# Halved subtractions in attention and weight tiles at every third unit of an MX feed-forward layer

## The chip, the cores and the metric

One core of one Trainium2 chip. The metric is device time in microseconds (us) of one execution. A profiled execution was read for everything that is said of single instructions. TensorE multiplies matrices, VectorE, ScalarE and GpSimd work on elements, SyncE issues the transfers (its queue is SP in the rows). In the profile TensorE is PE (its weight loads PEld), VectorE is DVE, ScalarE is ACT and GpSimd is POOL.

## The reference

Two layers of gated cross-attention and feed-forward on x of 16 x 256 x 512 values:

```
x = x + tanh(g_xattn[0]) * L0_xattn(layernorm(x), ctx, ctx)      # softmax over q^T k, 512 x 512 per batch
x = x + tanh(g_ffn[0])   * L0_ffn(layernorm(x), gate, up, down)  # inner size 2048
x = x + tanh(g_xattn[1]) * L1_xattn(layernorm(x), ctx, ...)      # a decayed mean of the context
x = x + tanh(g_ffn[1])   * L1_ffn(layernorm(x), fp4 weights)     # inner size 1408
```

In L0_ffn (the MX layer) both operands of each product, activations and weights, are first rounded in blocks of 32 values: a block is divided by its scale (its largest magnitude over 448), rounded to FP8 and multiplied by the scale again. All products are wanted at nearly fp32 precision.

## The kernel before

Every product is computed as three: each operand is split into a high part (a copy in the multiplier's format, made by ScalarE) and a low part (the value less the high part), and high x high, high x low and low x high are summed (`split_matmul`, L113 in the rows).

`attend` goes over the 16 batch items in a pipeline of passes `t`: in one pass it normalises item t, computes the scores of item t-1 and the output of item t-2. GpSimd makes the low parts of K, Q and V in `k_lo`, `q_lo` and `v_lo` (L321 to L333), one subtraction of 128x1024 each. In the same passes the first 24 weight tiles of the MX layer (128x512 each) are rounded, one and two per pass in turn. VectorE scales a tile (`w_values`, L491 to L501), ScalarE makes the rounder from its magnitude, VectorE limits and adds the rounder (`w_round`, L503 to L507), and GpSimd subtracts it again and multiplies by the scale (`w_values`, L335 to L341). TensorE transposes the tile into the bank pT (`turn_w`, L639), ScalarE copies the high part, and VectorE makes the low part (`w_low`, L512). The next tile's transposition waits until this low part is made. Each engine executes its own list in the order in which the loop over t writes it.

`mx_ffn` is a pipeline of units `u`. There are 32 row tiles of x (128 rows each) and 4 chunks of 512 inner features. A unit is one row tile with one chunk: `gate_up` (24 products of 128x512), SiLU on ScalarE (L906), `hidden`, rounding, transposition (`turn_h`) and `down` (12 products) into a bank that sums the chunks of a visit. A visit is a row tile with the chunks done in a row. In the first pass (units 0 to 63) the 32 row tiles are visited with chunks 0 and 1; each is normalised, rounded and transposed (`turn_x`), its two parts are written to memory, and the sum is added to x. In the second pass (units 64 to 127) the tiles come back from memory (`reload`) with chunks 2 and 3. The residual x is loaded into one buffer XR, added to (`add_y`, L1021), and stored before the next is loaded.

In the first pass the weight tiles 24 to 47, for chunks 2 and 3, are rounded on the side: tile 24 + k begins in unit 2k (`w_at`, L734): VectorE's `w_values` at the end of unit u, its `w_round` at the end of u + 1 with GpSimd's end of it (`quantise_back`, L757), TensorE's `turn_w` behind the products of u + 2, ScalarE's `w_high` and VectorE's `w_low` (L1016) at the head of u + 3. The transposes of x and of the weights share the bank pX in turn: each waits until the low part of the one before is made (`pX_free`, L834). What x needs on VectorE falls on even units (rounding, statistics, `add_y`) and odd units (scaling, low part L986). VectorE's list for a unit in the MX layer:

```
w_low(u-3's tile); hidden(u-1); h_low(u-3); h_round(u-1)
even u: x_round, norm_stats, add_y      odd u: x_values, x_low
w_values(tile that begins in u); w_round(tile that began in u-1)
```

`fp4_ffn` is the last stage; the change leaves it as it is.

Of the kernel before, what the change touches and what calls it, by code (L numbers as in the profile page):

```python
# [27 lines left out]
P = 128  # L28
# [103 lines left out]
def attend(nc, io, shared, W):  # L132
# [7 lines left out]
    with ExitStack() as ctx:  # L140
# [85 lines left out]
        def _(sp):  # L226
# [5 lines left out]
            def load_c(n):  # L232
                if n >= 2:
                    sp.wait_ge(klo_ready, n - 1)
                sp.dma_start(C[:, n % 2], c_in[n]).then_inc(c_loaded[n % 2], 16)

            def load_ct(n):
                if n >= 1:
                    sp.wait_ge(vlo_ready, n)
                sp.dma_start(CT[:], ct_in[n]).then_inc(ct_loaded, 16)  # L240
# [27 lines left out]
            for t in range(T_ALL):  # L268

                while next_w < min(NW, w_first(t + 2)):  # L270
                    load_w(next_w)
                    next_w += 1
                if 3 <= t + 2 < B:
                    load_x(t + 2)
                if 1 <= t - 1 < B:
                    load_ct(t - 1)
                if 2 <= t + 2 < B:
                    load_c(t + 2)
                if t == B:
                    sp.wait_ge(klo_ready, B)  # L280
# [15 lines left out]
        def _(pool):  # L296
# [24 lines left out]
            def k_lo(n):  # L321
                h = n % 2
                pool.wait_ge(khi_ready, n + 1)
                pool.tensor_tensor(Kp[1][:, h], C[:, h], Kp[0][:, h].bitcast(F32), ALU.subtract).then_inc(klo_ready, 1)

            def q_lo(n):
                pool.wait_ge(qhi_ready, n + 1)
                pool.tensor_tensor(Qp[1][:], Q[:], Qp[0][:].bitcast(F32), ALU.subtract).then_inc(qlo_ready, 1)

            def v_lo(n):  # L330
                h = n % 2
                pool.wait_ge(vhi_ready, n + 1)
# [27 lines left out]
        def _(act):  # L360
# [11 lines left out]
            def norm(n, t):  # L372
                h = n % 2
                act.wait_ge(shift_ready, n + 1)
                if n:
                    act.wait_ge(qlo_ready, n)
# [74 lines left out]
        def _(dve):  # L451
# [137 lines left out]
        def _(pe):  # L589
# [10 lines left out]
            def scores(n):  # L600
                h = n % 2
                pe.wait_ge(klo_ready, n + 1)
                pe.wait_ge(qlo_ready, n + 1)
# [19 lines left out]
            def out(n):  # L623
                h = n % 2
                pe.wait_ge(vlo_ready, n + 1)
# [53 lines left out]
def mx_ffn(nc, io, shared, Ws):  # L679
# [6 lines left out]
    NV = 2 * NT  # L686
    NU = 2 * NV
    HALF = NU // 2
# [3 lines left out]
    with ExitStack() as ctx:  # L692
# [18 lines left out]
        xe_loaded, xr_loaded, xr_stored = m.sems("xe_loaded", 2), m.sem("xr_loaded"), m.sem("xr_stored")  # L711
# [19 lines left out]
        def rows(v):  # L731
            return slice(v % NT * P, (v % NT + 1) * P)
# [33 lines left out]
        def _(sp):  # L766
# [23 lines left out]
            def reload(v):  # L790
                sp.wait_ge(gu_ready, 2 * (v - 2) + 2)
                sp.wait_ge(xt_stored[v % 2], 16 * NT)
                for part in (0, 1):
                    sp.dma_start(XT[part][:, v % 2].bitcast(F32), shared["xT"][part][v % NT].rearrange("p (k i) -> p k i", i=P))\
# [13 lines left out]
            for u in range(first, last):  # L808
# [16 lines left out]
        @block.tensor  # L825
        def _(pe):
            user = []
# [23 lines left out]
            def gate_up(u):  # L851
                v, c = u // 2, u % 2
                W = Ws[u // HALF]
                if c == 0 and v < NT:
                    pe.wait_ge(x_hi, v + 1)
                    pe.wait_ge(x_lo, v + 1)
                elif c == 0:
                    pe.wait_ge(xt_loaded[v % 2], 32 * ((v - NT) // 2 + 1))
                if u in (HALF, HALF + 1):
                    pe.wait_ge(w_hi, (c + 1) * CHUNK_TILES)  # L860
                    pe.wait_ge(w_lo, (c + 1) * CHUNK_TILES)
                if u >= 2:
                    pe.wait_ge(h_ready, u - 1)
                for out, at in ((pG[u % 2], 0), (pU[u % 2], 512)):
                    for k in range(DB):
                        mm = split_matmul(pe, out[:], [x[:, v % 2, k] for x in XT],
                                          [w[:, c, k, at:at + 512] for w in W], k == 0, k == DB - 1)
# [8 lines left out]
            def down(u):  # L876
                v, c = u // 2, u % 2
                W = Ws[u // HALF]
# [22 lines left out]
        def _(act):  # L901
# [28 lines left out]
            def x_high(v):  # L930
                act.wait_ge(x_turned, v + 1)
                if v >= 2:
                    act.wait_ge(gu_ready, 2 * (v - 2) + 2)
# [33 lines left out]
        def _(dve):  # L967
# [50 lines left out]
            def add_y(v):  # L1018
                dve.wait_ge(down_done, 2 * v + 2)
                dve.wait_ge(xr_loaded, 16 * (v + 1))  # L1020
                dve.scalar_tensor_tensor(out=XR[:], in0=pY[v % 2][:], scalar=gates[:, 2:3],  # L1021
                                         in1=XR[:], op0=ALU.mult, op1=ALU.add).then_inc(y_added, 1)

            for u in range(first, last):
# [8 lines left out]
                if u % 2 == 0:  # L1033
# [636 lines left out]
```

## Time and profile before

| | us |
|---|---|
| median of 3 runs (2377.14 to 2379.37) | 2379.23 |
| the profiled execution, all | 2377.43 |
| its span, first to last instruction | 2375.6 |

Busy in the span: TensorE 2100.5 us (88%), VectorE 1672.9 (70%), GpSimd 769.0 (32%), ScalarE 712.5 (30%). Attention ends at about 343 us; the MX layer's first pass lies between there and about 1037 us, its second between there and about 1625; the FP4 layer follows. A share of busy time is an average over these stages. In the lists of instructions the first number is the start, the second the duration; a bracket at the end of a line gives the idle time of the engine ahead of it and who ended it. In windows the length is followed by the busy time and the count of PE, PEld, DVE, ACT and POOL, and these by the granted clock of TensorE, the DMA share and GB/s.

### The profile page before, as it was taken

The numbers are of one execution on the slowest core, as the hardware profiler recorded it, in microseconds if no ns is written. First come the engines' busy times: TensorE is split into PE (matmuls) and PEld (weight loads), VectorE is DVE, ScalarE is ACT, GpSimd is POOL, SyncE is SP. The second block draws the span as 40 slices with busy tenths as digits, with TensorE's granted clock in tenths as the row PEclk, the third lists the DMA queues.
The fourth block names the chain that finished last, engine by engine and source line by source line (L and its number), as shares of the span: only waits on it lengthen the run. The fifth ranks groups of instructions, "written<-read, shape, count | busy, mean of one in ns | idle before, by whom it ended". The sixth has DMA issues, their size and how long they took to land. (4 is left out here: it accounts for less than half of the span.)

```text
span 2375.6 us, 26899 instructions
## 1 busy us (share of the span) xinstructions
PE 2100.5 (88%) x9270; PEld 1680.3 (71%) x9270; DVE 1672.9 (70%) x2875; ACT 712.5 (30%) x1247; POOL 769.0 (32%) x759
## 2 busy tenths in 40 slices
PE   4686857888888989999999999992889999999998
PEld 3565645667767768888888888881668778877876
DVE  6988847888888888854455445445878678767753
ACT  5565622222222223221112112210432332232232
POOL 4666614455455444422222222222421101101100
PEclk9888978999999999999999999996999999999999
DMA  3334321222222122122111111112201100110100
GB/s 133 129 127 161 108 76 49 67 71 73 70 71 76 67 67 76 65 69 62 62 54 63 62 54 62 63 45 77 81 22 45 44 19 27 45 36 9 35 18 18
DMA packets 87619, 151.96 MB, mean 64 GB/s; under 512 B 8243, under 2 KB 20659, under 8 KB 87492
## 3 DMA queue, kind: packets, MB, share of 16 engines
q1 hardware_dynamic: 87492, 150.36, 19.1%
q8 instruction: 69, 1.13, 0.2%
q14 instruction: 58, 0.48, 0.1%
HBM read 99.96 MB, written 50.36 MB: 63 GB/s over the span
## 5 line engine op out<-in xcount | busy, mean ns | idle before, releaser
L761 POOL TENSOR_TENSOR h_quantised<-h_quantised,h_rounders 128x512 f32<-128x512 f32 x128 | 149.2, 1166 | 705.3 <-DVE h_quantised L755 705.3
L992 DVE TENSOR_TENSOR h_quantised<-h_quantised,pUp 128x512 f32<-128x512 f32 x128 | 87.7, 685 | 293.8 <-ACT h_quantised L906 293.8
L1366 DVE SCALAR_TENSOR_TENSOR h<-p3R,gate_scales,h 128x512 f32<-128x512 f32 x264 | 197.7, 749 | 38.3 <-ACT h L1468 30.5
L113 PE MATMUL pGate<-mx_w_hi,xT_hi 128*128 128x512 f32 x512 | 213.6, 417 | 6.5 <-DVE xT_lo L986 3.9
L113 PE MATMUL pY<-mx_w_hi,hT_hi 128*128 128x512 f32 x512 | 213.1, 416 | 1.6 <-DVE hT_lo L1001 1.6
L113 PE MATMUL pGate<-mx_w_lo,xT_hi 128*128 128x512 f32 x512 | 210.3, 411 | 0.0
L113 PE MATMUL pGate<-mx_w_hi,xT_lo 128*128 128x512 f32 x512 | 209.7, 410 | 0.0
L113 PE MATMUL pY<-mx_w_hi,hT_lo 128*128 128x512 f32 x512 | 202.3, 395 | 0.0
L113 PE MATMUL pUp<-mx_w_hi,xT_hi 128*128 128x512 f32 x512 | 202.2, 395 | 0.0
L113 PE MATMUL pUp<-mx_w_lo,xT_hi 128*128 128x512 f32 x512 | 202.2, 395 | 0.0
L113 PE MATMUL pUp<-mx_w_hi,xT_lo 128*128 128x512 f32 x512 | 202.2, 395 | 0.0
L113 PE MATMUL pY<-mx_w_lo,hT_hi 128*128 128x512 f32 x512 | 202.1, 395 | 0.0
L906 ACT ACTIVATE h_quantised<-pGate 128x512 f32<-128x512 f32 x128 | 75.9, 593 | 372.4 <-PE pHT L831 370.7
L1534 PE MATMUL p3R<-x3T_hi,fp_w_hi 128*128 128x512 f32 x352 | 140.6, 399 | 11.7 <-ACT h L1468 9.0
L763 POOL TENSOR_TENSOR h_quantised<-h_quantised,h_scales 128x512 f32<-128x512 f32 x128 | 144.6, 1129 | 10.0
L113 PE MATMUL p3U<-x3T_hi,fp_w_hi 128*128 128x512 f32 x352 | 141.2, 401 | 5.6 <-DVE h L1373 5.5
L1373 DVE TENSOR_TENSOR h<-h,p3U 128x512 f32<-128x512 f32 x88 | 60.0, 682 | 119.9 <-PE p3U L113 119.8
L912 ACT ACTIVATE hT_hi<-pHT 128x512 fp32r<-128x512 f32 x128 | 76.6, 599 | 224.9 <-PE pY L113 224.9
L113 PE MATMUL p3U<-x3T_lo,fp_w_hi 128*128 128x512 f32 x352 | 140.6, 399 | 0.0
L113 PE MATMUL p3U<-x3T_hi,fp_up_down_w_lo 128*128 128x512 f32 x352 | 140.3, 399 | 0.0
L113 PE MATMUL p3Y<-fp_w_hi,h_lo 128*128 128x512 f32 x352 | 139.0, 395 | 0.0
L1534 PE MATMUL p3R<-x3T_lo,fp_w_hi 128*128 128x512 f32 x352 | 138.9, 395 | 0.0
(185 smaller groups left out, 4982.9 us busy)
## 6 DMA issues: line engine op xcount, KB each, us to landing
w_tiles<-in_w_tiles SPq DMA_DIRECT2D x48, 256.0 KB, 3.0
x_tiles<-in_x SPq DMA_DIRECT2D x16, 512.0 KB, 3.9
ctx_tiles<-in_ctx SPq DMA_DIRECT2D x16, 512.0 KB, 4.9
ctx_transposed<-in_ctxT SPq DMA_DIRECT2D x16, 512.0 KB, 4.9
x_after_attention<-x_tiles SPq DMA_DIRECT2D x16, 512.0 KB, 3.0
x_quantised<-x_after_attention SPq DMA_DIRECT2D x32, 256.0 KB, 2.7
x_residual<-x_after_attention SPq DMA_DIRECT2D x32, 256.0 KB, 2.7
x_quantisedT_hi<-xT_hi SPq DMA_DIRECT2D x32, 256.0 KB, 2.0
```

The source lines that it names most:

```text
L113: mm = pe.matmul(out, stationary[a], moving[b], start=first and n == 0, stop=last and n == 2)
L761: pool.tensor_tensor(V_, V_, A_, ALU.subtract).then_inc(sub, 1)
L763: pool.tensor_tensor(Vb, Vb, scale.unsqueeze(2).to_broadcast([P, NS, BLOCK]), ALU.mult).then_inc(deq, 1)
L906: act.activation(V[:, u % 2], pG[u % 2][:], ACT.Silu).then_inc(silu_ready, 1)
L912: act.activation(HT[0][:], pH[:].rearrange("p (k i) -> p k i", i=P), ACT.Copy).then_inc(h_hi, 1)
L992: dve.tensor_tensor(V_, V_, pU[u % 2][:], ALU.mult).then_inc(h_ready, 1)
L1366: dve.scalar_tensor_tensor(out=H[:, h], in0=ring(b * DB + g)[:], scalar=gate_s[:, b * DB + g:b * DB + g + 1], in1=H[:, h], op0=ALU.mult, o ...
L1373: dve.tensor_tensor(H[:, h], H[:, h], pU[:], ALU.mult).then_inc(h_ready, 1)
L1534: mm = pe.matmul(ring(b * DB + g)[:], gate_w(0, g, b, 0), XT[part][:, slot, g], start=part == 0, stop=part == 1)
```

## The change

In attention k_lo, q_lo and v_lo issue two subtractions of 128x512 in place of one of 128x1024, and those who wait for them count two. The subtraction of the rounder moves from GpSimd's `w_values` to the end of VectorE's `w_round`.

In the MX layer the 24 weight tiles begin in units 0, 3, 6, 9, 12, 15, 19 and so on to 72, and the last is done in unit 75. The second pass visits row tiles 0 to 15 with chunk 2 alone, 16 to 31 with chunks 2 and 3, and then 0 to 15 with chunk 3 alone, so that chunk 3 is first used in unit 81: 128 units as before, in 80 visits instead of 64, and 16 row tiles pass through memory once more. In the second pass the residual uses the two buffers XE in turn instead of XR, with a load issued two visits ahead.

```diff
@@ -321,21 +321,22 @@
             def k_lo(n):
                 h = n % 2
                 pool.wait_ge(khi_ready, n + 1)
-                pool.tensor_tensor(Kp[1][:, h], C[:, h], Kp[0][:, h].bitcast(F32), ALU.subtract).then_inc(klo_ready, 1)
+                for k in range(ST):
+                    pool.tensor_tensor(Kp[1][:, h, k], C[:, h, k], Kp[0][:, h, k].bitcast(F32), ALU.subtract).then_inc(klo_ready, 1)
 
             def q_lo(n):
                 pool.wait_ge(qhi_ready, n + 1)
-                pool.tensor_tensor(Qp[1][:], Q[:], Qp[0][:].bitcast(F32), ALU.subtract).then_inc(qlo_ready, 1)
+                for k in range(ST):
+                    pool.tensor_tensor(Qp[1][:, k], Q[:, k], Qp[0][:, k].bitcast(F32), ALU.subtract).then_inc(qlo_ready, 1)
 
             def v_lo(n):
                 h = n % 2
                 pool.wait_ge(vhi_ready, n + 1)
-                pool.tensor_tensor(Vp[1][:, h], CT[:], Vp[0][:, h].bitcast(F32), ALU.subtract).then_inc(vlo_ready, 1)
+                for half in (slice(0, 2), slice(2, 4)):
+                    pool.tensor_tensor(Vp[1][:, h, half], CT[:, half], Vp[0][:, h, half].bitcast(F32), ALU.subtract).then_inc(vlo_ready, 1)
...
             def w_values(i):
                 w = L[:, i % NL]
-                pool.wait_ge(w_front, i + 1)
-                pool.tensor_tensor(w, w, A[:, i % 2], ALU.subtract).then_inc(w_sub, 1)
...
                 dve.tensor_scalar(A[:, i % 2], A[:, i % 2], ROUNDER_MIN, None, ALU.max).then_inc(w_max_ready, 1)
                 dve.wait_ge(w_max_ready, i + 1)
                 dve.tensor_tensor(L[:, i % NL], L[:, i % NL], A[:, i % 2], ALU.add).then_inc(w_front, 1)
+                dve.wait_ge(w_front, i + 1)
+                dve.tensor_tensor(L[:, i % NL], L[:, i % NL], A[:, i % 2], ALU.subtract).then_inc(w_sub, 1)
...
-    NV = 2 * NT
-    NU = 2 * NV
-    HALF = NU // 2
+    EARLY = NT // 2
+    visits = [(t, (0, 1)) for t in range(NT)]
+    visits += [(t, (2,)) for t in range(EARLY)] + [(t, (2, 3)) for t in range(EARLY, NT)] + [(t, (3,)) for t in range(EARLY)]
+    NV = len(visits)
+    units = [(v, c) for v, (_, chunks) in enumerate(visits) for c in chunks]
+    NU = len(units)
+    first_unit = [units.index((v, chunks[0])) for v, (_, chunks) in enumerate(visits)]
+    last_unit = [units.index((v, chunks[-1])) for v, (_, chunks) in enumerate(visits)]
+    visit_ending = {u: v for v, u in enumerate(last_unit)}
+    source_visit = [max((w for w in range(v) if visits[w][0] == t), default=None) for v, (t, _) in enumerate(visits)]
+    final_visit = [all(w <= v for w in range(NV) if visits[w][0] == t) for v, (t, _) in enumerate(visits)]
...
+        def residual(v):
+            return XR[:] if v < NT else XE[:, v % 2]
...
+        W_SPAN = first_unit[NT + EARLY] - 4
+        w_base = {i: (i - FIRST_W) * W_SPAN // (LAST_W - FIRST_W) for i in range(FIRST_W, LAST_W)}
+        w_tile_at = {u: i for i, u in w_base.items()}
 
         def w_at(u, lag):
 
-            i = FIRST_W + (u - lag) // 2
-            return i if (u - lag) % 2 == 0 and FIRST_W <= i < LAST_W else None
+            return w_tile_at.get(u - lag)
...
             def load_residual(v):
-                if v:
-                    sp.wait_ge(xr_stored, 16 * v)
+                if 1 <= v < NT:
+                    sp.wait_ge(xr_stored[(v - 1) % 2], times(v - 1))
+                elif v >= NT + 2:
+                    sp.wait_ge(xr_stored[v % 2], times(v - 2))
+                elif v >= NT:
+                    sp.wait_ge(x_turned, NT)
+                if v >= NT:
+                    sp.wait_ge(xr_stored[source_visit[v] % 2], times(source_visit[v]))
                 source = shared["x1"] if v < NT else shared["xm"]
-                sp.dma_start(XR[:], source[rows(v), :]).then_inc(xr_loaded, 16)
+                sp.dma_start(residual(v), source[rows(visits[v][0]), :]).then_inc(xr_loaded[v % 2], 16)
 
             def store_residual(v):
                 sp.wait_ge(y_added, v + 1)
-                target = shared["xm"] if v < NT else shared["x2"]
-                sp.dma_start(target[rows(v), :], XR[:]).then_inc(xr_stored, 16)
+                target = shared["x2"] if final_visit[v] else shared["xm"]
+                sp.dma_start(target[rows(visits[v][0]), :], residual(v)).then_inc(xr_stored[v % 2], 16)
...
             def reload(v):
-                sp.wait_ge(gu_ready, 2 * (v - 2) + 2)
+                sp.wait_ge(gu_ready, last_unit[v - 2] + 1)
...
-                if u % 2 == 0:
-                    if NT <= u // 2 + 1 < NV:
-                        reload(u // 2 + 1)
-                    if 0 <= (u - 6) // 2 < NV:
-                        store_residual((u - 6) // 2)
-                        if (u - 6) // 2 + 1 < NV:
-                            load_residual((u - 6) // 2 + 1)
-                    i = w_at(u, 2)
-                    if i is not None and i + NL < LAST_W:
-                        load_w(i + NL)
-            sp.wait_ge(xr_stored, 16 * NV)
+                v = visit_ending.get(u - 1)
+                if v is not None and NT <= v + 2 < NV:
+                    reload(v + 2)
+                v = visit_ending.get(u - 5)
+                if v is not None:
+                    store_residual(v)
+                    if v >= NT - 2 and v + 2 < NV:
+                        load_residual(v + 2)
+                    if v + 1 < NT:
+                        load_residual(v + 1)
+                i = w_at(u, 2)
+                if i is not None and i + NL < LAST_W:
+                    load_w(i + NL)
+            for parity in (0, 1):
+                sp.wait_ge(xr_stored[parity], times(NV - 2 + (NV + parity) % 2))
...
             def gate_up(u):
-                v, c = u // 2, u % 2
-                W = Ws[u // HALF]
-                if c == 0 and v < NT:
+                v, c = units[u]
+                W = Ws[c // 2]
+                if u == first_unit[v] and v < NT:
...
-                if u in (HALF, HALF + 1):
-                    pe.wait_ge(w_hi, (c + 1) * CHUNK_TILES)
-                    pe.wait_ge(w_lo, (c + 1) * CHUNK_TILES)
+                if c >= 2 and c not in seen:
+                    seen.add(c)
+                    pe.wait_ge(w_hi, (c - 1) * CHUNK_TILES)
+                    pe.wait_ge(w_lo, (c - 1) * CHUNK_TILES)
...
             def down(u):
...
-                if c == 0 and v >= 2:
+                if u == first_unit[v] and v >= 2:
                     pe.wait_ge(y_added, v - 1)
                 for k in range(KB):
-                    mm = split_matmul(pe, pY[v % 2][:], [h[:, k] for h in HT], [w[:, c, k, 1024:1536] for w in W],
-                                      c == 0 and k == 0, c == 1 and k == KB - 1)
+                    mm = split_matmul(pe, pY[v % 2][:], [h[:, k] for h in HT], [w[:, c % 2, k, 1024:1536] for w in W],
+                                      u == first_unit[v] and k == 0, u == last_unit[v] and k == KB - 1)
...
             def add_y(v):
-                dve.wait_ge(down_done, 2 * v + 2)
-                dve.wait_ge(xr_loaded, 16 * (v + 1))
-                dve.scalar_tensor_tensor(out=XR[:], in0=pY[v % 2][:], scalar=gates[:, 2:3],
-                                         in1=XR[:], op0=ALU.mult, op1=ALU.add).then_inc(y_added, 1)
+                dve.wait_ge(down_done, last_unit[v] + 1)
+                dve.wait_ge(xr_loaded[v % 2], times(v))
+                dve.scalar_tensor_tensor(out=residual(v), in0=pY[v % 2][:], scalar=gates[:, 2:3],
+                                         in1=residual(v), op0=ALU.mult, op1=ALU.add).then_inc(y_added, 1)
...
-                    if 0 <= (u - 6) // 2 < NV:
-                        add_y((u - 6) // 2)
...
+                if u - 5 in visit_ending:
+                    add_y(visit_ending[u - 5])
```

## Rows read from the trace of the kernel before

**Rows 1.** The span in 40 equal slices: busy tenths of two engines
```profile
PE   4686857888888989999999999992889999999998
...
DVE  6988847888888888854455445445878678767753
```

**Rows 2.** Waits, 0 to 340 us (in total, times, longest one)
```profile
PE pWeightsT L647 <- DVE mx_w_lo L512: 79.8, 8, 10.2
```

**Rows 3.** Groups by line, 0 to 340 us (busy us, mean ns, idle)
```profile
L501 DVE TENSOR_TENSOR w_tiles<-w_tiles,w_scale_inverses 128x512 f32<-128x512 f32 x24 | 48.2, 2006 | 0.8
...
L338 POOL TENSOR_TENSOR w_tiles<-w_tiles,w_rounders 128x512 f32<-128x512 f32 x24 | 27.9, 1161 | 44.7 <-DVE w_tiles L507 44.7
```

**Rows 4.** In order of time, 140 to 180 us, VectorE (start, duration)
```profile
167.86 2.55 DVE L501 TENSOR_TENSOR w_tiles<-w_tiles,w_scale_inverses 128x512 f32<-128x512 f32 x1
...
178.04 2.77 DVE L507 TENSOR_TENSOR w_tiles<-w_tiles,w_rounders 128x512 f32<-128x512 f32 x1
```

**Rows 5.** The same stretch, GpSimd
```profile
167.46 2.40 POOL L328 TENSOR_TENSOR q_lo<-q,q_hi 128x1024 fp32r<-128x1024 f32 x1 [3.27 <-ACT q_hi L384]
...
177.82 2.45 POOL L324 TENSOR_TENSOR k_lo<-ctx_tiles,k_hi 128x1024 fp32r<-128x1024 f32 x1
```

**Rows 6.** Busy time by engine in two windows of two units
```profile
602.20:624.50 22.30, 18.81 (x82) 14.89 (x81) 19.66 (x35) 6.35 (x12) 10.89 (x12) 0.92 0.22 72
964.60:982.70 18.10, 18.10 (x85) 14.68 (x84) 14.88 (x26) 5.26 (x10) 8.16 (x10) 1.00 0.22 73
```

**Rows 7.** In order of time, ScalarE: the silu of units 1, 47 and 63
```profile
380.72 0.58 ACT L906 ACTIVATE h_quantised<-pGate 128x512 f32<-128x512 f32 x1
...
891.75 0.60 ACT L906 ACTIVATE h_quantised<-pGate 128x512 f32<-128x512 f32 x1 [0.59 <-PE pHT L831]
...
1036.63 0.60 ACT L906 ACTIVATE h_quantised<-pGate 128x512 f32<-128x512 f32 x1 [4.90 <-PE pHT L831]
```

**Rows 8.** Waits, 500 to 900 us
```profile
PE pXT L831 <- DVE mx_w_lo L1016: 48.9, 18, 3.5
```

**Rows 9.** In order of time, 600 to 617 us, VectorE: a tile's parts
```profile
604.55 1.05 DVE L744 TENSOR_SCALAR h_scales<-h_scales 128x16 f32<-128x16 f32 x1
...
611.66 0.67 DVE L742 TENSOR_REDUCE w_scales<-w_tiles 128x16 f32<-128x512 f32 x1
612.37 0.96 DVE L744 TENSOR_SCALAR w_scales<-w_scales 128x16 f32<-128x16 f32 x1
...
616.01 0.69 DVE L1016 TENSOR_TENSOR mx_w_lo<-pXT,mx_w_hi 128x512 fp32r<-128x512 f32 x1 [1.67 <-ACT mx_w_hi L946]
```

**Rows 10.** In order of time, 964 to 983 us, VectorE: units without a tile
```profile
966.70 0.18 DVE L744 TENSOR_SCALAR h_scales<-h_scales 128x16 f32<-128x16 f32 x1
...
972.33 0.75 DVE L1021 SCALAR_TENSOR_TENSOR x_residual<-pY,tanh_gates,x_residual 128x512 f32<-128x512 f32 x1
...
981.98 0.68 DVE L986 TENSOR_TENSOR xT_lo<-pXT,xT_hi 128x512 fp32r<-128x512 f32 x1
```

**Rows 11.** The same stretch, GpSimd
```profile
972.34 1.16 POOL L761 TENSOR_TENSOR x_quantised<-x_quantised,x_rounders 128x512 f32<-128x512 f32 x1
```

**Rows 12.** In order of time, 974 to 985 us, TensorE
```profile
976.00 0.60 PE L831 MATMUL pXT<-identity,x_quantised 128*128 128x128 f32 x4
...
981.81 0.39 PE L113 MATMUL pUp<-mx_w_hi,xT_lo 128*128 128x512 f32 x1
982.04 0.60 PE L831 MATMUL pHT<-identity,h_quantised 128*128 128x128 f32 x4
```

**Rows 13.** In order of time, 618 to 622 us, TensorE behind a wait
```profile
619.60 0.63 PE L113 MATMUL pGate<-mx_w_lo,xT_hi 128*128 128x512 f32 x1
```

**Rows 14.** In order of time, 1200 to 1225 us, SyncE's queue
```profile
1212.86 0.32 SPq L794 DMA_DIRECT2D xT_hi<-x_quantisedT_hi  x1
...
1221.12 0.32 SPq L776 DMA_DIRECT2D x_residual<-x_after_half_ffn  x1
```

**Rows 15.** In order of time, VectorE at the end of the MX layer
```profile
1621.58 0.75 DVE L1021 SCALAR_TENSOR_TENSOR x_residual<-pY,tanh_gates,x_residual 128x512 f32<-128x512 f32 x1 [4.64 <-DMA x_residual<-x_after_half_ffn]
```

More of the change, by code:

```diff
@@ L233, in load_c @@
                 if n >= 2:
-                    sp.wait_ge(klo_ready, n - 1)
+                    sp.wait_ge(klo_ready, (n - 1) * ST)
                 sp.dma_start(C[:, n % 2], c_in[n]).then_inc(c_loaded[n % 2], 16)
@@ L238, in load_ct @@
                 if n >= 1:
-                    sp.wait_ge(vlo_ready, n)
+                    sp.wait_ge(vlo_ready, n * 2)
                 sp.dma_start(CT[:], ct_in[n]).then_inc(ct_loaded, 16)
@@ L279, in _ @@
                 if t == B:
-                    sp.wait_ge(klo_ready, B)
+                    sp.wait_ge(klo_ready, B * ST)
                     const(WoutT, io["W_outT"].rearrange("(e p) n -> p e n", p=P), projections_loaded)
@@ L375, in norm @@
                 if n:
-                    act.wait_ge(qlo_ready, n)
+                    act.wait_ge(qlo_ready, n * ST)
                 act.activation(Q[:, t], X[:, n % NX, t], ACT.Identity, bias=shift[:, h, t:t + 1],
@@ L601, in scores @@
                 h = n % 2
-                pe.wait_ge(klo_ready, n + 1)
-                pe.wait_ge(qlo_ready, n + 1)
+                pe.wait_ge(klo_ready, (n + 1) * ST)
+                pe.wait_ge(qlo_ready, (n + 1) * ST)
                 for e in range(DB):
@@ L624, in out @@
                 h = n % 2
-                pe.wait_ge(vlo_ready, n + 1)
+                pe.wait_ge(vlo_ready, (n + 1) * 2)
                 for e in range(DB):
@@ L709, in mx_ffn @@
         pH, pX = m.psum("pHT"), m.psum("pXT")
-        xe_loaded, xr_loaded, xr_stored = m.sems("xe_loaded", 2), m.sem("xr_loaded"), m.sem("xr_stored")
+        xe_loaded, xr_loaded, xr_stored = m.sems("xe_loaded", 2), m.sems("xr_loaded", 2), m.sems("xr_stored", 2)
         xt_loaded, xt_stored = m.sems("xt_loaded", 2), m.sems("xt_stored", 2)
@@ L729, in mx_ffn, with rows, times @@
         first, last = -4, NU + 6
-        def rows(v):
-            return slice(v % NT * P, (v % NT + 1) * P)
+        def rows(t):
+            return slice(t * P, (t + 1) * P)
+        def residual(v):
+            return XR[:] if v < NT else XE[:, v % 2]
+        def times(v):
+            return 16 * (v // 2 + 1)
+        W_SPAN = first_unit[NT + EARLY] - 4
+        w_base = {i: (i - FIRST_W) * W_SPAN // (LAST_W - FIRST_W) for i in range(FIRST_W, LAST_W)}
+        w_tile_at = {u: i for i, u in w_base.items()}
         def w_at(u, lag):
-            i = FIRST_W + (u - lag) // 2
-            return i if (u - lag) % 2 == 0 and FIRST_W <= i < LAST_W else None
+            return w_tile_at.get(u - lag)
         def quantise_front(dve, order, n, V_, scale, inverse):
@@ L790, in reload @@
             def reload(v):
-                sp.wait_ge(gu_ready, 2 * (v - 2) + 2)
+                sp.wait_ge(gu_ready, last_unit[v - 2] + 1)
                 sp.wait_ge(xt_stored[v % 2], 16 * NT)
                 for part in (0, 1):
-                    sp.dma_start(XT[part][:, v % 2].bitcast(F32), shared["xT"][part][v % NT].rearrange("p (k i) -> p k i", i=P))\
+                    sp.dma_start(XT[part][:, v % 2].bitcast(F32), shared["xT"][part][visits[v][0]].rearrange("p (k i) -> p k i", i=P))\
                         .then_inc(xt_loaded[v % 2], 16)
@@ L812, in _ @@
                     spill((u + 1) // 2)
-                if u % 2 == 0:
-                    if NT <= u // 2 + 1 < NV:
-                        reload(u // 2 + 1)
-                    if 0 <= (u - 6) // 2 < NV:
-                        store_residual((u - 6) // 2)
-                        if (u - 6) // 2 + 1 < NV:
-                            load_residual((u - 6) // 2 + 1)
-                    i = w_at(u, 2)
-                    if i is not None and i + NL < LAST_W:
-                        load_w(i + NL)
-            sp.wait_ge(xr_stored, 16 * NV)
+                v = visit_ending.get(u - 1)
[13 more added lines that the diff above has]
+                sp.wait_ge(xr_stored[parity], times(NV - 2 + (NV + parity) % 2))
         @block.tensor
         def _(pe):
-            user = []
+            user, seen = [], set()
             def turn(target, source, turned):
@@ L866, in gate_up @@
                         mm = split_matmul(pe, out[:], [x[:, v % 2, k] for x in XT],
-                                          [w[:, c, k, at:at + 512] for w in W], k == 0, k == DB - 1)
+                                          [w[:, c % 2, k, at:at + 512] for w in W], k == 0, k == DB - 1)
                 mm.then_inc(gu_ready, 1)
@@ L876, in down @@
             def down(u):
-                v, c = u // 2, u % 2
-                W = Ws[u // HALF]
+                v, c = units[u]
+                W = Ws[c // 2]
                 pe.wait_ge(h_hi, u + 1)
                 pe.wait_ge(h_lo, u + 1)
-                if c == 0 and v >= 2:
+                if u == first_unit[v] and v >= 2:
                     pe.wait_ge(y_added, v - 1)
                 for k in range(KB):
-                    mm = split_matmul(pe, pY[v % 2][:], [h[:, k] for h in HT], [w[:, c, k, 1024:1536] for w in W],
-                                      c == 0 and k == 0, c == 1 and k == KB - 1)
+                    mm = split_matmul(pe, pY[v % 2][:], [h[:, k] for h in HT], [w[:, c % 2, k, 1024:1536] for w in W],
+                                      u == first_unit[v] and k == 0, u == last_unit[v] and k == KB - 1)
                 mm.then_inc(down_done, 1)
@@ L932, in x_high @@
                 if v >= 2:
-                    act.wait_ge(gu_ready, 2 * (v - 2) + 2)
+                    act.wait_ge(gu_ready, last_unit[v - 2] + 1)
                     act.wait_ge(xt_stored[v % 2], 32 * (v // 2))
```

2 lines of the change are left out of this document (1 added, 1 removed).

## The prediction

> **What bounds the kernel now.** I read the span in slices first, then the waits of a stage, then its instructions in order of time. A slice is 59.4 us. In slices 16 to 27, nearly all in the MX layer's second pass, and from slice 31 to 39, the FP4 layer, TensorE is busy for nine tenths and more [rows 1]. The change takes no product away, so what can be won lies in the two stages in front: attention and the first MX pass.
>
> In attention the waits name the bound: eight times, once in two passes over t, TensorE waits some 10 us for VectorE's L512 [rows 2]. VectorE is late there because of single instructions far above their own length: the multiplication L501 takes 2.01 us in the mean over its 24 [rows 3], where the same shape takes 0.69 us elsewhere. The order of time shows with whom it collides. One L501 starts at 167.86 and ends at 170.41; GpSimd's q_lo runs from 167.46 to 169.86 [rows 4, 5]. So VectorE gets through 0.55 us after GpSimd's instruction ends, which is about its own work. The addition L507 at 178.04 stands in the same way behind k_lo [rows 4, 5].
>
> In the first MX pass two units with a weight tile take 22.2 us: from unit 1 to unit 47 there are 511.0 us for 23 pairs; from there to unit 63, without tiles, 144.9 us for 8 pairs, 18.1 each [rows 7]. Without a tile TensorE is busy throughout and VectorE for 14.9 of 18.1 us; with one VectorE is busy for 19.7 of 22.3 us, and TensorE is not full [rows 6]. TensorE then waits for VectorE's L1016, 48.9 us in 18 waits [rows 8]. So 23 pairs are bound by VectorE, 8 by TensorE.
>
> **The change, part by part.**
>
> *Halves (attention).* A waiting VectorE instruction should get in after the first half, about 1.2 us sooner. That is nearly always so for the first tile of a pass, against q_lo: 15 passes (in the first nothing collides), 15 x 1.2 = 18.0 us. For the second tile of every other pass, against v_lo and k_lo, L507 saves one half of k_lo, 1.2 us, but L497 or the new subtraction will meet another half; I take 0.7 x 8 = 5.6 us. The scores wait for k_lo and q_lo; q_lo ends some 0.7 us later than now, while TensorE is still at its wait of 10 us in one pass and in the output products in the other, so this costs nothing. 32 more GpSimd instructions for K and Q, and 16 for V, have together the length of the old ones.
>
> *The subtraction moved (attention).* GpSimd loses 24 of 1.16 us [rows 3], which sit beside other work. VectorE gains 24 of the length of an addition of this shape, 0.69 us less the overlap with the next, 0.61: 14.6 us, all on the path that TensorE waits for; queued behind it are L512 and so the scores. What comes back is in the second tile's 0.7: GpSimd ends the tile before sooner. The Trainium skill (Perfetto Trace Analysis, section Optimizing Scalar/DVE Operations) says that moving work between these two engines may not help, as they share a port; by it those 5.6 us would not come, and attention would save 3 us, not 9. No row shows which.
>
> Sum for attention: 14.6 - 18.0 - 5.6 = -9 us. Bounds: +15, if no half lets VectorE in; below, L501 loses all that it has over 0.69, 24 x 1.31 = 31.5, and L507 in the eight passes 8 x 2.08 = 16.6 [rows 3, 4], less 14.6: -33. I take -9, from the rows of single collisions.
>
> *Tiles spread (first MX pass).* Now 24 tiles stand in 48 units, one in two, always starting in an even unit. After it they start at 0, 3, 6, 9, 12, 15, 19 and so on: 20 in units 0 to 60 and 4 behind, where VectorE has room. In a pair bound by VectorE one tile takes: front (L742 to L748, 611.66 to 614.26) 2.6 us, of which 0.8 is the collision of L744, 0.96 against 0.18; the rounding, L753 and L755, 0.28 + 0.69 less the overlap, 0.9; the low part L1016, 0.6, and 1.67 us waiting for ScalarE ahead of it; and 0.9 that GpSimd's end of the tile costs the next h_scales, 1.05 against 0.18 [rows 9, 10]. That is 6.7 us, and leaves 22.2 - 6.7 = 15.5 for two units without a tile.
>
> With a distance of 3 the wait of 1.67 goes for a tile that starts in an even unit: ScalarE's w_high no longer stands behind a w_absolute that waits for the end of VectorE's unit. Such a tile costs 5.0. A tile that starts in an odd unit loses the collision of L744 (GpSimd is idle then), but its rounding falls at the end of an even unit, behind the residual addition at 972.33, while GpSimd ends x from 972.34 on in two instructions [rows 10, 11]: some 1.3 us of collisions. And its turn_w stands in an odd unit, behind turn_x, in the same PSUM bank: TensorE is ready for it at 982.04, but x_low runs until 982.66 [rows 10, 12], and then the transposes (0.6), ScalarE's high part (0.6) and the signals come before VectorE has its low part: a new wait of 1.5 us. Such a tile costs 0.6 + 1.8 + 0.9 + 1.3 + 0.9 + 1.5 = 7.0.
>
> VectorE's path for units 1 to 63: 31 x 15.5 + 10 x 5.0 + 10 x 7.0 = 601 us. TensorE's: 31 x 18.1 + 20 x 0.6 = 573 us. So VectorE still binds, by little. That holds if it may run late in a tile's first unit (10.9 us of work against 8.8) and catch up in the next two. turn_x tolerates a delay of some 1.4 us: GpSimd's two instructions for x, 1.16 and 1.05 from 972.34 on, end at 974.6, and TensorE takes x up at 976.0 [rows 11, 12]. If nothing is caught up, unit by unit the longer of the two engines gives 629 us. I take 605, near the first since the surplus of 2 us in a unit is little more than what is tolerated: 655.9 - 605 = -51 us. The bounds are 573 and 629.
>
> *Second pass.* Four tiles' transposes move behind unit 63, where TensorE is full: +2 us. 16 more visits bring 16 additions of 0.75 us on VectorE, 16 residual loads, 16 stores and 32 reloads on SP. VectorE is busy for four to five tenths of this pass [rows 1], so the additions are hidden. SP's list, now one in two units, comes once a unit for 32 units: from reload to residual load it takes 1212.86 to 1221.44, 8.6 us [rows 14], with the wait for the store in it; a unit is 8.8 us. What queues behind that wait is the next reload, and gate_up needs it a unit and a down later, some 12 us after it is due, so a delay of up to 8 us is hidden. The PSUM bank of the output is reused after two units, not four; the addition ends 6.2 us after a unit's start, and the next down is due at 9.4. At the end two residual buffers in turn let the last load go before the last but one store, and most of the last addition's wait of 4.64 us [rows 15] goes: -2 us.
>
> Sum: -9 - 51 + 2 - 2 = -60 us. The profiled execution took 2377.4 us in all (span 2375.6), the median of the runs 2379.2, 1.8 more. So 2317 by the profiled one, **2319 us** as a median.
>
> **Rivals.**
> *TensorE binds the first pass.* The collisions are counted from moments when VectorE is late; if it is early, several fall away. For it: VectorE idles for 3 us in a pair without a tile [rows 6]. Against it: the odd tiles' wait comes from x_low, not from a collision. Then 573: 2379 - 83 - 9 = 2287, and 2263 with attention at -33. Chance 0.18.
> *No slack is shared, no half lets in.* 629 and +15: 2379 - 27 + 15 = 2367; with attention at -9, 2343. The second half starts right behind the first on GpSimd, and nothing in the rows shows who comes first. Chance 0.14 for 2340 to 2372.
> *The clock (slower).* Place: TensorE at the odd tiles' turn_w. After the waits at turn_x it runs products of 0.63 us, the lower level of 1.2 GHz, where 0.39 is usual [rows 12, 13], and the pair's mean clock is 0.92 [rows 6]. Neighbouring products start some 0.2 us further apart there, so a unit of 36 costs 7 us more. From 9 of the 62 units on the gain is gone; with ten, one for every odd tile, 2319 + 70 = 2389. Against it: today's waits are over twice as long, and only about 8 products follow at this level. Chance 0.04.
> *The change does nothing that counts*, both gains cancelling: 2375 to 2384. Chance 0.02.
>
> **How the numbers follow.** The forecast (2300 to 2340) has 0.62. A measurement can tell about 0.2%, 5 us, from no change. Slower: 0.04 from the clock. Same: 0.02, and 0.01 of the unshared slack: 0.03. Faster: 0.93. The range leaves out the outer half of the first two rivals: **2283 to 2352**.
>
> **What would show it.** L501 near 1.3 us in the mean and L507 under 1.0; TensorE's wait for L512 still some 9 us. The distance from unit 1 to unit 63 at 605 us; pairs of units near 19.5, in a pattern of 19 units; L1016 waiting for ScalarE only in tiles with an odd start. The second pass at 8.83 us a unit with no wait for DMA. Wrong would be: waits of SP or of TensorE for reloads behind unit 64, a mean clock below 0.95 between 500 and 900 us, or attention longer than now.

## The result and the profile after

The changed kernel took 2383.4 us against 2378.2 for the kernel before (medians of 16 runs each), a ratio of 1.002 with an interval of 1.0012 to 1.0028: not 60 us faster, but 5 us slower. One of the 16 runs of the changed kernel took 3505 us at a granted clock of 0.557 and is left out of the ratio. The profiled execution took 2383.25 us (span 2381.5).

The stages, by the start of ScalarE's silu in single units of the two profiles (and by the first load of the FP4 layer):

| us | before | after |
|---|---|---|
| start to unit 0 (attention) | 372.2 | 368.8 |
| unit 1 to 63 (first MX pass) | 655.9 | 657.4 |
| unit 63 to 127 (second pass) | 565.5 | 566.6 |
| unit 127 to the FP4 layer's first load | 22.6 | 26.2 |
| from there to the end | 750.8 | 754.0 |

From unit 0 to unit 1 it is 8.5 us in both. The last row is code that the change leaves alone; in the twelve profiles below it lies between 751.3 and 754.0 us, so a difference of 3 us there says nothing. The four rows above it add up to +2.8 us: about half of what the changed profile is longer lies in the last row and is not explained here. The forecast of -51 us for the first pass has become +1.5.

In attention the single collisions are cut to half and less, as forecast, but a new row stands among them. Groups by line, 0 to 340 us (busy us, mean ns, idle), VectorE, against [rows 3]:

```profile
L502 DVE TENSOR_TENSOR w_tiles<-w_tiles,w_scale_inverses 128x512 f32<-128x512 f32 x24 | 32.9, 1371 | 0.8
...
L510 DVE TENSOR_TENSOR w_tiles<-w_tiles,w_rounders 128x512 f32<-128x512 f32 x24 | 24.5, 1023 | 0.8
```

L502 is the old L501, 1.37 us instead of 2.01. L510 is the moved subtraction: 1.02 us in the mean, where this shape takes 0.69 when it meets nobody. In order of time, VectorE, then GpSimd, the stretch that answers to [rows 4, 5]:

```profile
166.73 1.45 DVE L502 TENSOR_TENSOR w_tiles<-w_tiles,w_scale_inverses 128x512 f32<-128x512 f32 x1
...
172.38 1.18 DVE L498 TENSOR_SCALAR w_scales<-w_scales 128x16 f32<-128x16 f32 x1
...
177.61 1.67 DVE L510 TENSOR_TENSOR w_tiles<-w_tiles,w_rounders 128x512 f32<-128x512 f32 x1
```

```profile
166.33 3.00 POOL L330 TENSOR_TENSOR q_lo<-q,q_hi 128x512 fp32r<-128x512 f32 x2 [4.72 <-ACT q_hi L385]
...
177.02 3.41 POOL L325 TENSOR_TENSOR k_lo<-ctx_tiles,k_hi 128x512 fp32r<-128x512 f32 x2 [2.24 <-ACT k_hi L371]
```

L502 gets in between the two halves of q_lo, after 1.45 us instead of 2.55, and q_lo as a whole lasts 0.6 us longer. But where L507 stood behind k_lo, the new L510 stands now, and L498, which took 0.2 us, waits for a half of v_lo.

In the first MX pass six units take 64.8 us, two tiles among them, where three pairs with a tile each took 66.6 (22.2 each) in the kernel before. VectorE is busy for less (54.9 us, against 59.0 in three such pairs), and waits more. Busy time by engine in this window (PE, PEld, DVE, ACT, POOL, then the clock):

```profile
654.90:719.70 64.80, 58.42 (x261) 46.81 (x261) 54.90 (x92) 18.11 (x31) 29.77 (x34) 0.95 0.20 69
```

In order of time, three views of the same stretch. VectorE:

```profile
668.86 0.69 DVE L1024 TENSOR_TENSOR h_quantised<-h_quantised,pUp 128x512 f32<-128x512 f32 x1 [1.18 <-ACT h_quantised L938]
...
716.85 0.68 DVE L1018 TENSOR_TENSOR xT_lo<-pXT,xT_hi 128x512 fp32r<-128x512 f32 x1
720.83 0.69 DVE L1048 TENSOR_TENSOR mx_w_lo<-pXT,mx_w_hi 128x512 fp32r<-128x512 f32 x1 [3.30 <-ACT mx_w_hi L978]
```

ScalarE:

```profile
667.71 0.63 ACT L974 ACTIVATE w_rounders<-w_tiles 128x512 bf16<-128x512 f32 x1 [7.17 <-DVE w_tiles L769]
668.25 0.58 ACT L938 ACTIVATE h_quantised<-pGate 128x512 f32<-128x512 f32 x1
...
719.72 0.60 ACT L938 ACTIVATE h_quantised<-pGate 128x512 f32<-128x512 f32 x1 [2.12 <-PE pHT L862]
720.21 0.59 ACT L978 ACTIVATE mx_w_hi<-pXT 128x512 fp32r<-128x512 f32 x1
```

TensorE:

```profile
717.68 1.09 PE L862 MATMUL pXT<-identity,w_tiles 128*128 128x128 f32 x4 [3.71 <-DVE xT_lo L1018]
718.56 1.06 PE L862 MATMUL pHT<-identity,h_quantised 128*128 128x128 f32 x4
```

Two chains are to be read here. **Chain 1**, once per tile: at 667.71 ScalarE has waited 7.17 us for VectorE's front of the tile, since w_absolute stands at the end of its list for the unit; the silu of the next unit stands behind it, and VectorE, which has just finished, waits 1.18 us for that silu. **Chain 2**, once per tile that begins in an odd unit: x_low ends at 717.5, then turn_w (1.09 us where 0.60 is usual; the granted clock from 717.6 to 719.7 is 0.50, the level of 1.2 GHz), then turn_h, then silu, which waits for turn_h since it writes the buffer that turn_h reads, then w_high, then at 720.83 w_low. VectorE idles for 3.30 us (2.4 to 3.3 in most odd tiles), TensorE for 3.71.

At the end of the MX layer, VectorE in order of time, against [rows 15]:

```profile
1617.69 0.69 DVE L1033 TENSOR_TENSOR hT_lo<-pHT,hT_hi 128x512 fp32r<-128x512 f32 x1 [3.90 <-ACT hT_hi L944]
1618.30 1.40 DVE L1053 SCALAR_TENSOR_TENSOR x_quantised<-pY,tanh_gates,x_quantised 128x512 f32<-128x512 f32 x2
1624.27 0.75 DVE L1053 SCALAR_TENSOR_TENSOR x_quantised<-pY,tanh_gates,x_quantised 128x512 f32<-128x512 f32 x1 [4.56 <-DMA x_quantised<-x_after_half_ffn]
```

And TensorE in the same stretch, the down product of unit 127:

```profile
1619.19 0.47 PE L113 MATMUL pY<-mx_w_hi,hT_hi 128*128 128x512 f32 x1 [2.22 <-DVE x_quantised L1053]
```

The two additions that run at 1618.30 are those of units 125 and 126. The products of unit 125 had ended at about 1611.7, but its addition stands behind h_low of unit 127 on VectorE's list. Two things hang on this addition. The down product of unit 127 takes the bank that it frees, and waits 2.22 us for it; that product ends at 1622.2. And the last residual load takes the buffer of unit 125, so it is issued only when the sum of that unit is stored, in SP's list:

```profile
1621.09 0.32 SPq L803 DMA_DIRECT2D x_quantised<-x_after_half_ffn  x1
```

The load ends last: the wait of 4.56 us for it at 1624.27 is as long as before.

### The profile page after: what moved, and what is told of

It is laid out like the page before. It is cut to its first block and busy times, and to the rows that moved or that the text cites. A ratio compares the mean times of both kernels' runs of the same rounds, so it can differ in the third digit from the quotient of the medians.

```text
span 2381.5 us, 27124 instructions
## 1 busy us (share of the span) xinstructions
PE 2111.2 (89%) x9270; PEld 1689.1 (71%) x9270; DVE 1695.2 (71%) x2915; ACT 714.9 (30%) x1247; POOL 754.7 (32%) x783
## 5 line engine op out<-in xcount | busy, mean ns | idle before, releaser
L113 PE MATMUL pY<-mx_w_hi,hT_hi 128*128 128x512 f32 x512 | 220.4, 430 | 3.2 <-DVE x_quantised L1053 3.2
L113 PE MATMUL pGate<-mx_w_hi,xT_hi 128*128 128x512 f32 x512 | 207.1, 405 | 7.0 <-DVE xT_lo L1018 3.9
L113 PE MATMUL pY<-mx_w_lo,hT_hi 128*128 128x512 f32 x512 | 208.5, 407 | 0.0
L113 PE MATMUL pY<-mx_w_hi,hT_lo 128*128 128x512 f32 x512 | 208.4, 407 | 0.0
L113 PE MATMUL pGate<-mx_w_lo,xT_hi 128*128 128x512 f32 x512 | 204.0, 399 | 0.0
L113 PE MATMUL pGate<-mx_w_hi,xT_lo 128*128 128x512 f32 x512 | 203.9, 398 | 0.0
L113 PE MATMUL p3Y<-fp_up_down_w_lo,h_hi 128*128 128x512 f32 x352 | 139.0, 395 | 0.0
```

The source lines that it names most:

```text
L113: mm = pe.matmul(out, stationary[a], moving[b], start=first and n == 0, stop=last and n == 2)
```

## The experiments

Theory A: the first pass gains nothing because of the two chains. Theory B: VectorE's own work and its collisions with GpSimd set the pace, and a wait that is taken away comes back elsewhere. Times are medians; each ratio is against runs of the kernel before that were taken beside them.

**Attention alone.** The parts of the diff in attention, with the MX layer as before.

> The attention part of the change alone, the MX layer as before. Theory A (the attention part is worth what the trace of the changed kernel shows, the MX layer beginning 3.4 us earlier): 3 to 4 us less than before, about 2375, and the silu of unit 0 at about 369 us. The prediction's own figure would be 9 us less, 2369, with unit 0 at 363. If the attention part were a loss that only looks like a gain because something else starts earlier: 2378 or more.

2376.4 us, ratio 0.999 (0.9981 to 1.0), the silu of unit 0 at 369.6 us. It is worth 1.1 us by the medians, with an interval that reaches no change, and 2.6 by unit 0: neither the forecast 9 nor a loss. Which of its two parts failed is asked below.

**The kernel before, w_absolute later.**

```diff
                 if 0 <= u - 1 < NU:
                     h_absolute(u - 1)
+                if w_at(u, 1) is not None:
+                    w_absolute(w_at(u, 1))
...
-                if w_at(u, 0) is not None:
-                    w_absolute(w_at(u, 0))
```

> The kernel before, with ScalarE's w_absolute moved behind h_absolute of the next unit, and nothing else. Theory A (a tile costs the 1.67 us that VectorE waits for ScalarE, because silu and w_high stand behind a w_absolute that waits for VectorE): a pair of units goes from 22.2 to about 20.5 us, 23 pairs, 38 us less, about 2340. Theory B (VectorE's own work and its collisions with GpSimd set the pair): no change, 2378.

2337.1 us, ratio 0.983 (0.9814 to 0.9847). From unit 1 to unit 63 it took 613.5 us, 42 less than before; a pair with a tile takes 20.4 us. So chain 1 was in the kernel before too, as the wait ahead of w_low, and theory B falls. Waits, 500 to 850 us, all that VectorE has left:

```profile
DVE mean_var L975 <- DVE ln_stats L972: 2.7, 17, 0.2
DVE x_residual L1021 <- issue: 0.3, 1, 0.3
```

**The changed kernel, odd tiles turned one unit later.**

```diff
+        w_turn_at = {u + 2 + u % 2: i for i, u in w_base.items()}
...
-                if w_at(u, 2) is not None:
-                    turn_w(w_at(u, 2))
+                if w_turn_at.get(u) is not None:
+                    turn_w(w_turn_at.get(u))
```

(and the same for the load behind it, and with `u - 1` for w_high and w_low)

> The changed kernel, with the transposition of the tiles that begin in an odd unit one unit later, so that no turn_w stands behind a turn_x in the same unit. Theory A (in the odd tiles a chain from x_low over turn_w, turn_h and silu to w_low holds VectorE for 4.1 us and TensorE for 3.7 us and the low clock behind it): TensorE's wait for x_low of 3.7 us at turn_w is gone, and six units take some 62 us in place of 64.8, since a wait for ScalarE of about 1.7 us as in the kernel before takes its place; 25 us less, about 2358. Theory B: no change, 2383, the wait merely moves to another instruction.

2363.4 us, ratio 0.9941 (0.9924 to 0.9957): 20 us less than the changed kernel, 18 of them in units 1 to 63 (639.5). Waits, 500 to 850 us:

```profile
PE pXT L863 <- DVE mx_w_lo L1049: 15.3, 4, 3.8
DVE mx_w_lo L1049 <- ACT mx_w_hi L979: 14.9, 9, 1.9
```

TensorE's wait for x_low and the wait of 3.3 us are gone, and one of at most 1.9 us, chain 1 as the kernel before has it, stands at nearly twice as many tiles: as expected, somewhat less than the chain's size. In sum the waits at w_low are even the same in this stretch, 14.9 us against 14.8 in the changed kernel; what is less are the waits behind the chain (0.2 us at hT_lo in place of 3.8, 1.7 at h_rounders in place of 4.8).

**The changed kernel, w_absolute later.** The edit of the second run, on the changed kernel.

> The changed kernel, with ScalarE's w_absolute moved behind h_absolute of the next unit. Theory A: VectorE's waits of 1.2 us for silu behind each tile's w_absolute go, 20 tiles, 24 us less, about 2359; the odd tiles' chain stays. Theory B: no change, 2383.

2356.5 us, ratio 0.9916 (0.99 to 0.9933), 27 us less than the changed kernel; units 1 to 63 in 630.5. Waits, 500 to 850 us:

```profile
PE pXT L862 <- DVE xT_lo L1018: 18.3, 5, 3.7
...
DVE mx_w_lo L1048 <- ACT mx_w_hi L978: 15.6, 7, 3.3
...
DVE h_quantised L1024 <- ACT h_quantised L938: 1.6, 2, 1.0
```

The waits for silu are down from 13.4 us to 1.6. Chain 2 is left as it was, 3.3 and 3.7 us long. So the two chains are separate, and each was worth some 20 to 27 us.

**Both.**

> The changed kernel with both: the odd tiles' transposition one unit later and ScalarE's w_absolute behind h_absolute of the next unit. Theory A: with both chains gone the step of the prediction that counted VectorE's own work is left: 31 x 15.5 + 10 x 5.0 + 10 x 5.5 = 585 us between the silu of unit 1 and of unit 63, TensorE 573; some 590 measured, and 2316 in all. Theory C (even so nothing of VectorE's slack in one unit serves another): about 615 us, 2341.

2330.2 us, ratio 0.9796 (0.978 to 0.9812), units 1 to 63 in 604.5 us: 53 less than the changed kernel, about the sum of the two (18 and 27) and some more. It lies between the two theories, 590 and 615. The waits that VectorE has left between 500 and 850 us are of many kinds (4.7 us at w_low, 4.2 for silu, 3.4 at h_rounders); what the 14 us above 590 are was not tried by itself, and the next run bears on it.

**Tiles in even units, w_absolute later.**

```diff
-        w_base = {i: (i - FIRST_W) * W_SPAN // (LAST_W - FIRST_W) for i in range(FIRST_W, LAST_W)}
+        w_base = {i: (i - FIRST_W) * W_SPAN // 2 // (LAST_W - FIRST_W) * 2 for i in range(FIRST_W, LAST_W)}
```

> The changed kernel with tiles that begin in even units alone, two or four units apart, and w_absolute moved. Theory A: a pair with a tile takes 20.4 us as in the kernel before with w_absolute moved, a pair without one 18.1: 20 x 20.4 + 11 x 18.1 = 607 us between units 1 and 63, about 2333 in all. If slack is shared between neighbouring pairs, up to 15 us less.

2320.8 us, ratio 0.9761 (0.9745 to 0.9777), units 1 to 63 in 592.7, 14 us under 607: so some of the slack is shared between neighbouring pairs.

**The changed kernel at the old spacing.**

```diff
+        w_base = {i: (i - FIRST_W) * 2 for i in range(FIRST_W, LAST_W)}
```

> The changed kernel with the tiles at every second unit as before: what is left of the change are attention and the other visits of the second pass. Units 1 to 63 take 656 us as before. Theory A (the second pass costs only in its tail, where the last residual loads are chained behind additions that stand behind h_low): 64 units of 8.83 us, then 3 to 4 us more than before between the silu of unit 127 and the first load of the FP4 layer; 2380 in all. If the 16 additional visits cost time themselves: units 63 to 127 take over 570 us.

2379.0 us, ratio 1.0007 (0.9997 to 1.0016); 655.3, 565.5 and then 26.2 us to the FP4 layer. So 16 more visits cost nothing in the second pass itself, and 3.6 us in the tail.

**Tiles in even units, w_absolute where it was.** The edit above without the other.

> The changed kernel with tiles that begin in even units alone, w_absolute where it was. Theory A: a pair with a tile takes 22.2 us as before, one without 18.1: 20 x 22.2 + 11 x 18.1 = 643 us between units 1 and 63, 14 us less than the changed kernel, about 2369. The prediction's own step (a distance of more than two takes away the wait for ScalarE, a tile costs 5.0) would give 31 x 15.5 + 20 x 5.0 = 581 for VectorE, 590 for both engines, about 2316.

2352.4 us, ratio 0.9893 (0.9877 to 0.991), units 1 to 63 in 628.1. That is 15 us better than expected, about what the run above gained by shared slack, but 38 us from the 590 that follow from the prediction's step. Taking w_absolute away from there is worth 35 us (592.7) at the same places of the tiles: the step is wrong, and this is its size here.

**The tail.**

```diff
+                if u > NU and u - 5 in visit_ending:
+                    add_y(visit_ending[u - 5])
                 if 0 <= u - 3 < NU:
                     h_low(u - 3)
```

> The run with even tiles and w_absolute moved (2320.8 us), and in the last units of the MX layer the residual addition ahead of h_low. Theory A (in the tail the additions of units 125 and 126 stand on VectorE behind the low parts of units 127 and 128 to come, so the last residual load goes late): 22.5 to 23.5 us between the silu of unit 127 and the first load of the FP4 layer in place of 25.9, 2.5 us less in all, about 2318. If the last load is bound by the transfer itself: 2320.8 again.

2317.6 us, ratio 0.9739 (0.9723 to 0.9755); the tail 23.0 us in place of 25.9, as expected. In this profile the last addition waits for TensorE's last product and no longer for the load, so it was the order of VectorE's list. The size is less sure: with this tail unchanged, seven profiles show 24.5 to 26.2 us, and in the last run below, with the edit, it is 23.6 and the last addition waits for its load again (2.87 us).

**Halves alone and the move alone.** The kernel before with one of the two attention edits each.

> The kernel before with the halves alone; the rounder's subtraction stays on GpSimd. The prediction's step: 18.0 + 5.6 = 23.6 us less, 2354.5. Theory A (the whole attention part is worth 2.6 us less by the silu of unit 0 in nine profiles, so with 14.6 for the moved subtraction the halves are worth 17): the silu of unit 0 at about 355 us, 2361 in all. Theory D (halves take away half of a collision, but TensorE's scores at the low clock and not VectorE alone set the two passes): 5 us less or little more, unit 0 at 367 or later.

> The kernel before with the moved subtraction alone; k_lo, q_lo and v_lo undivided. The prediction's step: 14.6 us more, 2393, the silu of unit 0 at 387 us. Theory D: less than that, since GpSimd's tile ends sooner and other collisions move: 5 us more, 2383.

The halves: 2353.9 us, ratio 0.9891 (0.9875 to 0.9908), unit 0 at 346.4: the prediction's figure, not theory A's 2361. The move: 2402.5 us, ratio 1.0095 (1.0078 to 1.0112), unit 0 at 398.0: 23.7 us more than before, above both figures. Groups by line, 0 to 345 us, of the halves, then of the move:

```profile
L504 DVE TENSOR_TENSOR w_tiles<-w_tiles,w_scale_inverses 128x512 f32<-128x512 f32 x24 | 31.8, 1325 | 0.8
L510 DVE TENSOR_TENSOR w_tiles<-w_tiles,w_rounders 128x512 f32<-128x512 f32 x24 | 24.3, 1014 | 0.8
```

```profile
L499 DVE TENSOR_TENSOR w_tiles<-w_tiles,w_scale_inverses 128x512 f32<-128x512 f32 x24 | 44.0, 1832 | 0.8
...
L507 DVE TENSOR_TENSOR w_tiles<-w_tiles,w_rounders 128x512 f32<-128x512 f32 x24 | 33.4, 1390 | 0.8
...
L495 DVE TENSOR_SCALAR w_scales<-w_scales 128x16 f32<-128x16 f32 x24 | 19.3, 804 | 0.8
L505 DVE TENSOR_TENSOR w_tiles<-w_tiles,w_rounders 128x512 f32<-128x512 f32 x24 | 16.6, 692 | 0.8
...
L503 DVE TENSOR_SCALAR w_rounders<-w_rounders 128x512 bf16<-128x512 bf16 x24 | 8.2, 343 | 1.4 <-ACT w_rounders L412 1.4
```

The same lines in the kernel before, beside L501 of [rows 3]:

```profile
L507 DVE TENSOR_TENSOR w_tiles<-w_tiles,w_rounders 128x512 f32<-128x512 f32 x24 | 31.2, 1299 | 0.8
...
L505 DVE TENSOR_SCALAR w_rounders<-w_rounders 128x512 bf16<-128x512 bf16 x24 | 14.5, 604 | 1.4 <-ACT w_rounders L414 1.4
...
L497 DVE TENSOR_SCALAR w_scales<-w_scales 128x16 f32<-128x16 f32 x24 | 4.7, 194 | 0.8
```

With the halves the multiplication and the addition lose 16.4 and 6.9 us, together 23.3. With the move L507 is the new subtraction, 1.39 us each and 33.4 in all, while L505, the addition that stood behind k_lo before, is down to 0.69: this collision moved to the new instruction, and the two together cost 18.8 us more than the addition alone. A second one is new. GpSimd's end of a tile is one instruction shorter, so v_lo starts sooner, and in seven tiles the tiny scaling L495 now stands behind all of it (VectorE, then GpSimd, in order of time):

```profile
188.92 2.29 DVE L495 TENSOR_SCALAR w_scales<-w_scales 128x16 f32<-128x16 f32 x1
```

```profile
188.78 2.40 POOL L333 TENSOR_TENSOR vT_lo<-ctx_transposed,vT_hi 128x1024 fp32r<-128x1024 f32 x1
```

That costs 14.6 us, and L503 and L499 give 6.3 and 4.2 back. The sum is +22.9 for 23.7 measured. Theory D falls: VectorE's list does set the two passes, and the two edits nearly cancel.

**All that helped.** Halves with the subtraction left on GpSimd, even tiles, w_absolute later, the tail.

> Everything that helped: the halves with the rounder's subtraction left on GpSimd, tiles in even units up to 72 with chunk 3 deferred, w_absolute moved, the tail's additions moved. Theory A (the parts lie in different stages and add up): 2317.6 - 24 = 2294, with the silu of unit 0 at about 346 us and 593 us between units 1 and 63. If attention's gain is given back at the start of the MX layer: over 2305.

2292.4 us, ratio 0.9636 (0.962 to 0.9652): faster than both kernels, 85 us less than the one before, and where the parts add up to. Unit 0 at 346.4, units 1 to 63 in 593.1. The span in slices, against [rows 1]:

```profile
PE   4787758999999999999999999973899999999997
...
DVE  6888838999999999766454545547977767867853
```

In the first pass now both engines are busy for nine tenths and more.

## Why the prediction was wrong

**The step that failed** is "With a distance of 3 the wait of 1.67 goes for a tile that starts in an even unit". I took the wait to belong to w_low, and looked only at who stands ahead of w_high on ScalarE. What stands behind w_absolute there is first the silu of the next unit, and every unit needs that. At a distance of 2 VectorE meets the wait at w_low, at a distance of 3 at the product with silu: 1.18 us in place of 1.67, for all tiles. Moving w_absolute away was worth 27 us in the first pass of the changed kernel, 35 with even tiles and 42 in the kernel before. Of the forecast gain of this step, 1.67 us a tile, 0.49 came.

**A term that was mis-sized**: the new wait of 1.5 us in odd tiles. It was seen at its place, but the chain was cut short: turn_h and silu stand between turn_w and w_high, and TensorE runs the two transpositions at its low level. It measures 3.30 us in the six units shown, and 0.8 more behind it at hT_lo; turning the odd tiles one unit later made the first pass 18 us shorter. Of six units, forecast at 58.5 us on VectorE (three pairs of 15.5, a tile of 5.0, one of 7.0), 64.8 came: 2.4 by two waits for silu, 1.8 by the longer chain, 0.8 behind it, and smaller ones at h_rounders (0.85) and in a collision of L769 (0.6). With both chains gone the pass took 604.5 us. That this is the forecast's 605 is luck: 605 had ten waits of 1.5 us for chain 2 in it.

**Attention**: the halves were forecast at 23.6 us and gave 25.0. The moved subtraction was forecast at 14.6 and cost 23.7. The step that failed there is "What comes back is in the second tile's 0.7: GpSimd ends the tile before sooner": that GpSimd is sooner did give 10.5 us back at L503 and L499, but it also brings v_lo onto the scaling L495, which costs 14.6, and the new subtraction with the addition costs 18.8. The Trainium skill (Perfetto Trace Analysis, section Optimizing Scalar/DVE Operations), by which the move may not help, was the better guide on the move. That the 3 us reckoned by it fit (in the profiles with both edits unit 0 begins 0.7 to 3.4 us earlier, 368.8 to 371.5 against 372.2) is luck: the 5.6 us that were not to come did come with the halves, and the move cost more than its 14.6.

**Second pass**: +2 forecast, +1.1 measured; the list of SP, the additions and the reloads are hidden as said. **Tail**: -2 forecast, +3.6 measured (+1.9 to +3.6 in the profiles with this tail). I looked at the load and its buffer, not at what stands ahead of the addition whose sum must be stored before that load: h_low of unit 127, on VectorE's list.

**The counts of work were right for even tiles**: a pair with a tile took 20.4 us in the kernel before with a later w_absolute, where 15.5 + 5.0 = 20.5. By them units 1 to 63 would take 31 x 15.5 + 20 x 5.0 = 581 us on VectorE with neither chain, some 590 for both engines, and the run with even tiles and a later w_absolute took 592.7. For odd tiles they are not shown: the run with both edits stayed 14 us above what they give. The rivals were about collisions, shared slack and the clock; none was another wait behind the same instruction. The clock rival's place was right (turn_w of the odd tiles), but the mean clock of the window is 0.95, and the twelve products behind the first wait (654.45 to 659.33 us) took 4.9 us in place of 3.0, where the rival had 7 for a unit. This is a part of the loss behind chain 2, and was not tried apart from it.

## What to carry to other kernels

Where a wait is to vanish because an instruction moves, list all that stands behind the late instruction in its own engine's queue: the next one there takes the wait over. An instruction that waits for the other engine's last work of a step belongs behind the next step's urgent work, not ahead of it: one moved line was worth 41 us in the kernel before; re-spacing the tiles without it gave nothing at every third unit, and 28 us in the first pass at even units alone (628.1 against 655.9). And a change with two edits that may cancel is worth running edit by edit: the halves gave 25 us, and the move beside them took some 23 back.

## What was not expected of the hardware

A GpSimd subtraction of 128x1024, cut in two and sent back to back, lets a waiting VectorE instruction in between each time (L501 from 2.55 to 1.45 us): it need not wait for GpSimd to fall idle. And a tiny scaling of 128x16 is held up by GpSimd as long as a large one: 1.18 us behind a half of v_lo (L498 of the changed kernel) and 2.29 behind the whole (L495 of the move alone), where 0.17 is usual. In attention TensorE's 24 products for the scores took 7.4 to 8.2 us behind six waits of 9.5 us in the changed kernel, and 7.5 behind waits of 10.1 us in the kernel before: a slightly shorter wait did not make them faster.
